# Four-layer transformer stack: next layer's keys and values made in the attention's fill, and two orders changed in the first block

## What was changed

The keys and values of layers 2 and 3 move out of `quantized_linear` and `gated_ffn` into attention 1 and 2: chunks 0 and 1 at step -5, chunk 2 at step -4, and one at each of the steps -3 to 0. They use the two banks that the transposed probabilities use from step 3 on, and PE waits there until all are copied out. In `routed_ffn`, DVE takes the moments of group n ahead of normalising group n-1, and ACT waits for the expert biases `b1` at its first Gelu and no longer ahead of its whole loop.

```diff
--- before.py
+++ after.py
@@ -880,6 +880,16 @@
 
             engine.wait_ge(shifted, 2 * NB)
 
+        ahead = L < 3
+        keys, b_tau = Keys(nc, ctx, f"at{L}", r, r.bank[4:6]) if ahead else None, b_heads[:, 0:NB]
+        tau_psum, tau_made = sem("tau_psum"), sem("tau_made")
+
+        def chunks(t):
+
+            if not ahead:
+                return ()
+            return [c for c in ((0, 1) if t == FIRST else (t - FIRST + 1,)) if c < Keys.CHUNKS]
+
         blanked = sem("blanked") if blanks is not None else None
         following = ffn(nc, r, ctx, x_final, scores_done, exps_all)
 
@@ -963,6 +973,11 @@
                     n = t + 5
                     if valid(n) and n % G == 0:
                         moments(n // G)
+                    if ahead and t == FIRST + 2:
+                        dve.wait_ge(tau_psum, 1)
+                        v.tensor_tensor(r.tau_bq[:, Keys.PLACE[L + 1], :], b_tau, r.tau[:, :], ALU.mult).then_inc(tau_made, 1)
+                if ahead:
+                    dve.wait_ge(tau_made, 1)
                 following.vector(dve)
 
             @block.scalar
@@ -1009,6 +1024,8 @@
                             act.wait_ge(shifted, 2 * n + h + 1)
                             e = exps[n % EB][:, 8 * h:8 * h + 8, :]
                             s.activation(e, e, ACT.Exp, scale=scale).then_inc(exps_ready, 1)
+                    for c in chunks(t):
+                        keys.scalar(act, L + 1, c, c)
                     if valid(m):
                         take_pT(m, 2)
                         take_pT(m, 3)
@@ -1035,6 +1052,11 @@
 
                 for t in STEPS:
                     m = t - 3
+                    if ahead and t == FIRST:
+                        keys.tensor_tau(L + 1, b_tau).then_inc(tau_psum, 1)
+                    if ahead and m == 0:
+                        pe.wait_ge(keys.taken, Keys.CHUNKS)
+                        pe.wait_ge(tau_made, 1)
                     if valid(m):
                         pe.wait_ge(probs_ready, m + 1)
                         turn(m, 0)
@@ -1075,6 +1097,8 @@
                             last = m_.matmul(b_scores[:, g, SC], r.ones_rows[rows, :], spread(r.delta3[rows, n, :], 1, Q4),
                                              start=False, stop=True, skip_group_check=True)
                         last.then_inc(scores_psum, 1)
+                    for c in chunks(t):
+                        keys.tensor(pe, L + 1, c, c)
                     if valid(m):
                         turn(m, 2)
                         turn(m, 3)
@@ -1188,9 +1212,9 @@
         def x_added(self, dve, n):
             if n == 0:
                 self.order.link(nc.vector.memset(mean_of[:, :], 1.0 / T))
-            else:
+            self.moments(n)
+            if n > 0:
                 self.normalise(dve, n - 1)
-            self.moments(n)
 
         def vector(self, dve):
             v = nc.vector
@@ -1294,7 +1318,6 @@
             s.activation(p_all[:, :], logits[:, :], ACT.Exp).then_inc(exps_ready, 1)
             act.wait_ge(gap_ready, 1)
             s.activation(choice[:, 0:K], choice[:, 0:K], ACT.Exp).then_inc(gap_exp_ready, 1)
-            act.wait_ge(b1_ready, 1)
 
             def step(t, u):
                 n, p = t + 2, u
@@ -1303,6 +1326,8 @@
                     after(act, hidden_psum, K * (n - 1))
                     s.activation(xnT[p][:, :], b_xnT[:, 0:T], ACT.Copy).then_inc(xnT_ready, 1)
                 n, p = t + 1, (u + 1) % 2
+                if isinstance(t, int) and n == 0:
+                    act.wait_ge(b1_ready, 1)
                 if valid(n):
 
                     after(act, out_psum, n - 1)
@@ -1397,8 +1422,6 @@
     normalised = sem("normalised")
     xd_ready, xdT_psum, xdT_ready, y_psum, x_done = sem("xd_ready"), sem("xdT_psum"), sem("xdT_ready"), sem("y_psum"), sem("x_done")
     b_wd, b_xdT, b_y = r.bank[0:3]
-    keys, b_tau = Keys(nc, ctx, "ql", r, r.bank[4:7]), r.bank[3][:, 0:NB]
-    tau_psum, tau_made = sem("tau_psum"), sem("tau_made")
     class Quantized(Following):
         def gpsimd(self, pool):
             for n in range(NG):
@@ -1437,18 +1460,13 @@
                     moments(n + 2)
                 if n > 0:
                     add_x(n - 1)
-            dve.wait_ge(tau_psum, 1)
-            v.tensor_tensor(r.tau_bq[:, Keys.PLACE[2], :], b_tau, r.tau[:, :], ALU.mult).then_inc(tau_made, 1)
             add_x(NG - 1)
-            dve.wait_ge(tau_made, 1)
             dve.wait_ge(x_done, NG)
 
         def scalar(self, act):
             s = nc.scalar
             act.wait_ge(wdT_psum, 1)
             s.activation(wdT[:, :], b_wd[:, 0:D], ACT.Copy).then_inc(wdT_ready, 1)
-            for c in range(Keys.CHUNKS):
-                keys.scalar(act, 2, c, c)
             for n in range(NG):
 
                 act.wait_ge(xdT_psum, n + 1)
@@ -1459,9 +1477,6 @@
             m = nc.tensor
             scores_done(pe)
             m.transpose(b_wd[:, 0:D], wd, r.ident[:, :]).then_inc(wdT_psum, 1)
-            keys.tensor_tau(2, b_tau).then_inc(tau_psum, 1)
-            for c in range(Keys.CHUNKS):
-                keys.tensor(pe, 2, c, c)
             pe.wait_ge(wdT_ready, 1)
             for n in range(NG):
 
@@ -1532,7 +1547,6 @@
         if i < 4:
             return r.L2_W2[:, 2 * i:2 * i + 2, :, :].rearrange("p e c d -> p (e c) d")
         return b2f[:, 4 * (i - 4):4 * (i - 4) + 4, :]
-    keys, b_tau = Keys(nc, ctx, "gf", r, r.bank[5:7]), b_total[:, 384:384 + NB]
     c1, _ = COL["L2_ffn_b1"]
     c3, _ = COL["L2_ffn_b3"]
 
@@ -1669,7 +1683,6 @@
             link(v.tensor_tensor(gates[:, 1, :], best[:, :, 1], gap[:, :], ALU.add))
             for i in range(NG):
                 link(v.tensor_tensor(r.x[:, four(i), :], r.x[:, four(i), :], spread(b_bf, 1, G), ALU.add))
-            link(v.tensor_tensor(r.tau_bq[:, Keys.PLACE[3], :], b_tau, r.tau[:, :], ALU.mult))
             dve.wait_ge(biases_ready, 1)
             dve.wait_ge(planned, 1)
             dve.wait_ge(folded_taken, ROUNDS)
@@ -1746,8 +1759,6 @@
                 if i + 1 < ROUNDS:
                     take_turned(i + 1)
                 take_folded(i)
-            for c in range(Keys.CHUNKS):
-                keys.scalar(act, 3, c, c)
             act.wait_ge(biases_ready, 1)
 
             for s in range(-2, SLOTS):
@@ -1825,16 +1836,12 @@
             self.logit(pe, 3)
             self.rank(pe, 3)
             m.matmul(b_bf, r.ones3[:, :], r.bias3[:, ROW["L2_ffn_bf"], :], start=True, stop=True, skip_group_check=True)
-            keys.tensor_tau(3, b_tau)
             sort.total(m, b_total).then_inc(total_psum, 1)
             turn_weights(0)
             for i in range(ROUNDS):
                 if i + 1 < ROUNDS:
                     turn_weights(i + 1)
                 fold_weights(i)
-            for c in range(Keys.CHUNKS):
-                keys.tensor(pe, 3, c, c)
-            pe.wait_ge(keys.taken, Keys.CHUNKS)
             pe.wait_ge(folded_taken, ROUNDS)
             pe.wait_ge(planned, 1)
             pe.wait_ge(placed, NG)
```

## The computation

```python
x = x + _L0_xcond_ref(ctx, _layernorm(x), len, pt, W_a, W_c)             # windowed attention
x = x + _L0_ffn_ref(_layernorm(x), W1, b1, W2, b2, Wr, br, gamma, beta)  # 2 of 8 experts for each sample, Gelu
x = x + _L1_xcond_ref(_layernorm(x), ctx, ctx, tau, delta, Wq, bq, Wk, bk, Wv, bv, Wo, bo)
x = x + _L1_ffn_ref(_layernorm(x), weight, bias)                         # fp6 rounding, then a linear layer
x = x + _L2_xcond_ref(...)                                               # as L1_xcond
x = x + _L2_ffn_ref(...)                                                 # 2 of 8 experts for each token
x = x + _L3_xcond_ref(...)                                               # as L1_xcond
x = x + _L3_ffn_ref(...)                                                 # 1 of 4 experts for each token

def _L1_xcond_ref(q, k, v, tau, delta, ...):                             # k = v = the context, never x
    qh, kh, vh = heads(q @ Wq.T + bq), heads(k @ Wk.T + bk), heads(v @ Wv.T + bv)   # 16 heads of 8
    a = softmax((qh . kh * tau + delta) / sqrt(8))
    return (a . vh) @ Wo.T + bo
```

## Baseline

| | |
|---|---|
| time, median of 3 runs | 744.31 us (741.19 to 744.92) |
| the profiled execution's own time | 742.01 us |
| its span | 740.3 us |
| PE busy | 555.9 us (75%) |
| DVE busy | 494.2 us (67%) |
| POOL busy | 390.7 us (53%) |
| ACT busy | 368.1 us (50%) |
| mean granted clock of PE | 0.85 of full speed |

### One profiled run, no edit

One profiled execution on the slowest core, in us unless ns is written; L12 is line 12 of the kernel. 1 busy time (PEld: TensorE's weight loads), 2 busy tenths in 40 slices (PEclk: granted clock), 3 DMA queues, 4 the chain that ended last, 5 costly groups with the idle time before them and its releaser, 6 DMA issues. The chain is left out here.

```text
span 740.3 us, 15878 instructions
## 1 busy us (share of the span) xinstructions
PE 555.9 (75%) x5293; PEld 452.5 (61%) x5294; DVE 494.2 (67%) x1317; ACT 368.1 (50%) x926; POOL 390.7 (53%) x496
## 2 busy tenths in 40 slices
PE   2894998748999963489998266999805799983696
PEld 1683988725777742257777264788702577763595
DVE  4976566658988797499886660455455998866132
ACT  2361755334878620357876032555403687850363
POOL 5723333257775410577744673366616886537144
PEclk9996899955999975569999578999955899995699
DMA  4194000099940000993000112222130000012231
GB/s 138 44 337 165 1 1 0 1 154 167 164 67 2 2 0 0 210 229 78 2 2 1 34 53 60 59 79 73 45 113 0 1 18 2 15 31 100 72 96 42
DMA packets 58021, 49.20 MB, mean 66 GB/s; under 512 B 5256, under 2 KB 52046, under 8 KB 57947
## 3 DMA queue, kind: packets, MB, share of 16 engines
q1 hardware_dynamic: 53262, 39.81, 25.1%
q0 software_dynamic: 3872, 7.40, 2.9%
q10 hardware_dynamic: 816, 1.07, 0.5%
HBM read 20.19 MB, written 28.13 MB: 65 GB/s over the span
## 5 line engine op out<-in xcount | busy, mean ns | idle before, releaser
L906 POOL TENSOR_TENSOR at_exps<-at_exps,at_rtotal 128x1232 f32<-128x1232 f32 x48 | 107.9, 2248 | 70.8 <-DVE at_rtotal L962 70.5
L975 ACT ACTIVATE at_pT<-banks 77x512 f32<-77x512 f32 x192 | 103.9, 590 | 31.1 <-PE banks L1025 31.1
L1025 PE MATMUL banks<-ident,at_exps 128*77 128x128 f32 x768 | 109.0, 287 | 6.8 <-ACT at_pT L975 5.7
L1025 PEld LDWEIGHTS banks<-ident,at_exps 128*77 128x77 f32 x768 | 88.4, 153 | 33.7 <-issue 26.0
L948 DVE TENSOR_REDUCE at_mx<-banks 128x16 f32<-128x1232 f32 x48 | 68.9, 1436 | 43.4 <-PE banks L1075 43.3
L954 DVE TENSOR_TENSOR at_exps<-banks,at_mx 128x616 f32<-128x616 f32 x96 | 72.3, 795 | 1.6
L961 DVE TENSOR_REDUCE at_total<-at_exps 128x16 f32<-128x1232 f32 x48 | 68.5, 1426 | 2.6 <-ACT at_exps L1011 2.6
L1011 ACT ACTIVATE at_exps<-at_exps 128x616 f32<-128x616 f32 x96 | 64.3, 718 | 6.0 <-DVE at_exps L954 6.0
L1579 POOL DMA_INDIRECT gf_y_rows<-gf_y,gf_target x46 | 45.2, 983 | 40.5 <-DVE gf_y L1699 27.2
L1072 PE MATMUL banks<-at_k_wide,at_qT 32*128 32x308 f32 x384 | 47.0, 564 | 24.0 <-DVE at_exps L954 24.0
L1032 PE MATMUL banks<-at_pT,at_v_wide 77*32 77x128 f32 x1536 | 62.8, 282 | 0.0
(11 more groups left out here) (397 smaller groups left out, 1362.0 us busy)
## 6 DMA issues: line engine op xcount, KB each, us to landing
gf_scratch<-blank SPq DMA_DIRECT2D x19, 520.0 KB, 13.4
sf_scratch<-blank SPq DMA_DIRECT2D x9, 1028.0 KB, 18.9
gf_rows<-gf_scratch SPq DMA_DIRECT2D x23, 130.0 KB, 2.2
sf_rows<-sf_scratch SPq DMA_DIRECT2D x19, 128.5 KB, 2.1
raw_L_W<-in_L_ffn_W SPq DMA_DIRECT2D x1, 2048.0 KB, 10.0
L_W<-in_L_ffn_W SPq DMA_DIRECT2D x2, 1024.0 KB, 13.2
at_exps<-gf_y_rows SPq DMA_DIRECT2D x4, 512.0 KB, 5.6
L_We<-in_L_ffn_We SPq DMA_DIRECT2D x1, 1024.0 KB, 5.8
```

Of the source, the lines that this page charges most:

```text
L906: p_.tensor_tensor(e[:, :, :], e[:, :, :], spread(rtotal[n % 2][:, :], 2, S), ALU.mult).then_inc(probs_ready, 1)
L975: s.activation(pT[:, Q4 * k:Q4 * k + Q4, :], b_pT[k % 2][0:S, :], ACT.Copy).then_inc(pT_ready, 1)
L1025: last = m_.transpose(b_pT[k % 2][0:S, T * i:T * i + T], exps[n % EB][:, Q4 * k + i, :], r.ident[:, :])
```

## Measured

The kernel now needs 1.2% less time.

| | before | after |
|---|---|---|
| time, median of 5 runs | 744.31 us (741.19 to 744.92) | 734.66 us (733.56 to 736.88) |
| ratio, with its 95% interval | | 0.9884 (0.9856 to 0.9912) |
| profiled execution: its own time | 742.01 us | 733.56 us |
| its span | 740.3 us | 731.7 us |
| mean granted clock of PE | 0.85 | 0.873 |

The account below looks back on a forecast made before the run. Each stage had its own limit: DVE's rounding (fp6), the sorted rows' DMA (gated), the bias wait (first block). 744.3 - 3.6 (bias wait) + 2 (fills) = 742.7 us; predicted 742.5, between 738.0 and 746.5 us.

Parts of the forecast that it names:

- the cost of the fills: Attention 1 and 2: first transpose about 1 us late, chunks about 0.5 us more, some regained; +1 us per fill.
- The bias wait: In `routed_ffn`, ACT's wait moved to the Gelu lets the first hidden tile run sooner; loop about 3.6 us earlier.
- way to slower: Both fills at half clock, each paying 4 us; DVE's weight rounding takes half the bias gain: 750.5 us; slower 0.11.
- The keys' old places: In the fp6 and gated parts the keys were hidden in PE's waits; taking them out gives nothing.
- The moments ahead: In `routed_ffn`, moments ahead of the normalise shorten only DVE's wait; PE's keys hold the means: 0.

## Looking back

### Why the prediction was wrong

The forecast was 742.5 us, between 738.0 and 746.5, with a chance of 0.59 for a time within 0.5% of the kernel before; measured were 734.66 us, 1.2% faster. The main cause of the measured time: PE's new work, the keys and values of the next layer, in the idle fills of attention 1 and 2 (their first steps, ahead of the first scores) brings TensorE to its full clock before the first scores, and from the start of these stages to the score maxima of their tile 6 the kernel got 4.04 and 2.20 us faster, two thirds of the gain of 9.65 us. With the same products merely repeated in the fills and the keys left in their old places, the kernel took 736.57 us against 743.16 before, and those stretches were 4.16 and 2.21 us shorter.

- **The step that failed: the cost of the fills, set at +1 us each, +2 us in all.** The prediction let the chunks make the first transpose late and hold up the chain, and gave the warmer clock a mention without a number of its own. Measured were -4.04 and -2.20 us. The delays were about as forecast: the first transpose comes 4.40 us behind the start of attention 1 and not 3.80, 0.6 us late (forecast 1), and the chunks behind it cost 0.66 us up to tile 0 (forecast 0.5), by two kernels that repeat all seven or only the first three chunks. What failed is the clock's return: the forecast of +1 us, from delays of 1 and 0.5, left about 0.5 us for it. The transposes and scores run in 0.27 and 0.80 us in place of 0.48 and 1.41, so that tile 0 is 0.31 us earlier in spite of the five chunks ahead of it. Tiles 0 to 4 are then 1.11 us quicker, and tiles 4 to 6, where PE was busy for 11.78 of 11.81 us at a mean clock of 0.76, are 2.62 us quicker at full clock. The trace of the kernel before shows the low clock: 0.50 from the first transpose to tile 4, in attention 1 and 2 alike. What was missing was to price it: 0.6 us for each set of scores, and 0.9 for each eight transposes of the probabilities (1.99 against 1.10).
- **Part of that gain is luck.** Up to tile 4 the two fills gave 1.42 and 1.58 us. From tile 4 to 6 they gave 2.62 and 0.61, because that stretch had taken 11.81 and 9.80 us before and took 9.18 or 9.19 in all three traced kernels with seven chunks in the fill. Attention 3 of the kernel before, with an idle fill, took 9.18 too: what there was to win behind tile 4 was set by how late the clock had come back before, which no row explains.
- **The bias wait: right, and close in size.** Predicted were 3.6 us, by letting ACT and PE make the first hidden tile while DVE still makes the biases. Measured with this edit alone, attention 1 started 2.99 us earlier, and the shift lasted to the end (3.19 at attention 3). The term was 0.6 too large: with the whole change the first output product starts 4.16 us earlier, but DVE's first sum behind it only 3.17, since DVE must first finish the rounding of the fp6 weights, at 77.6 us. The prediction had named this, for half of the term, in its way to slower.
- **The keys' old places give nothing: right.** The fp6 part kept PE's 6.59 us wait for DVE and gave 0.08 us, the gated part 0.35 us; PE's wait there for the sorted rows grew from 4.89 to 12.95 us.
- **The moments ahead give nothing: right.** The last normalise of the first block starts 4.89 us earlier, and the means behind it are 0.19 us earlier, since PE, at the keys of layer 1 until then, sets them. This edit had no run of its own; the other two, run apart, give ratios of 0.9974 and 0.9911, whose product is that of the whole change.
- **The way to slower** that was named, fills at half clock with every chunk in the chain, needed the chunks to come when the clock was down. With only the last four chunks repeated this happened in part: tile 0 was 0.53 and 1.12 us later, tile 6 1.13 us later in attention 1 and 0.58 earlier in attention 2, and the kernel's time was level (742.56 against 742.24 us). With the three chunks ahead of the first transpose repeated as well, tile 6 was 4.16 and 2.21 us earlier.

One question stays open. Why the clock comes back earlier at tile 4 in one kernel than in another isn't settled: with the first three chunks alone it had fallen before tile 1 and still came back as early as with all seven in attention 1, but not in attention 2. The same question stands behind the 1.26 us lost in the last feed-forward part, where the code is the same: behind PE's 12 us wait for the sorted rows the granted clock of the same stretch of 5 us was 0.92 before and 0.65 after. The other kernels with work in the fills lost 1.1 to 3.5 us from the start of attention 3 on, the one with the bias wait alone 0.06; no run shows why.

The Trainium skill (TensorE: Matmul & The Clock Gate, "What's actually happening") says that the throttled state is the default and that activity releases it. The traces agree at the ends, with 0.50 behind an 8.21 us idle stretch and 1.00 behind 4.4 us of key products; but PE was also held at 0.50 while it was busy for 5.17 of 5.78 us. The same section, in its note on the warm-up budget, calls the ramp's penalty less than 1% of a typical kernel span and advises against fitting it to a count of slow matmuls; here the two attentions gave 6.2 us of 740, 0.8%, which is no more than the page says, and it was still two thirds of the result.

### What to carry to other kernels

Where PE idles ahead of a latency-bound start, price the clock and not only the free time: read the granted clock of the stretch behind, and what the same shapes take at either level. Off-path products moved into that idle time can pay by the clock alone: here the places that they left gave 0.08 and 0.35 us, and merely repeating them gave the same. Put some ahead of the first dependent product; only between short links of the chain, they made tile 0 0.53 and 1.12 us later and the kernel no faster. And a wait that stands ahead of a whole loop belongs at its first user: ask what the engine could do before it needs the value.

### What the runs showed of the hardware that was not expected

- The clock of PE can stay at half for long although PE is busy: in the kernel before from the first transpose of attention 1 (153.26 us) to behind 182, with PE busy for 5.17 of the last 5.78 us before tile 4. With only the last four chunks repeated it rose for the scores of tiles 0 and 1, fell by tile 2, and stayed down at least to 183.79.
- A clock raised in the fill didn't last: in the changed kernel it fell again between the scores of tile 2 (0.80 us) and tile 3 (1.41 us), where PE was busy for 1.73 of 4.77 us, and was up again for the scores of tile 4. All three kernels with the seven chunks in the fill have the same 19.18 us from tile 0 to 4.
- The same work met another clock within one execution: from tile 4 to 6 the attention took 11.81, 9.80 and 9.18 us in the three layers of the kernel before.
- PE work whose results nobody reads made the kernel 0.9% faster (ratio 0.9914).
